# Router products moved into the recurrence, routing tables turned by VectorE, narrow bias products, second band addition on GpSimd

### What does this kernel compute?

```python
h = patches @ tok_w.T + tok_b                       # 128 images x 16 patches, width 128
x = layernorm(h)
q, k, v = split_heads(x @ qkv_w.T)                  # 8 heads of 16
for ws in (9, 17):                                  # two windows over |n - m| <= ws // 2
    out += softmax(where(dist <= ws // 2, q @ k.T / 4, -max)) @ v
h = h + (out / 2) @ proj_w.T + proj_b
x = layernorm(h)
logits = x @ router_w + router_b                    # 8 experts, the best 2 of each token
rw = softmax(top_2(logits))
for each choice k and expert e:                     # an LSTM over the 128 images
    for s in range(128):                            # tokens that were not chosen enter as zeros
        gates = (mask * x)[s] @ Wi + h_e @ Wh + b
        c_e = sigmoid(f) * c_e + sigmoid(i) * tanh(g);  h_e = sigmoid(o) * tanh(c_e)
        y[s] += mask * rw * (h_e @ Wo + bo)
h = h + y
```

### What was edited?

- In the second round the router's eight products no longer stand ahead of the first step; each stands alone in one of steps 1 to 8, and two warming products take their old place. Logits are added after steps 4 and 8, and the second table's chain runs from step 9 instead of step 1.
- A table is turned by one VectorE transpose (32x32 blocks, so four groups of 32 rows) instead of eight TensorE transposes and ScalarE copies. GpSimd makes the masks from it.
- Each product with the output bias becomes four of 32 rows and 32 columns. The bias is loaded four times.
- The tables in HBM hold two images side by side, each stored by four DMAs, so the reads of `mst` and `cst_s` in a step are strided.
- The second, wider band addition of each round is done by GpSimd into another buffer as soon as the scores are summed. GpSimd's addition of the first bias rows comes later.

```diff
-ROUTE_EXP = 13
+ROUTE_FROM = 9
+ROUTE_EXP = ROUTE_FROM + 12
+ROUTE_STORE = ROUTE_EXP + 12
...
-            def turn_routing(n, dst):
-                for t in range(ROW_TILES):
-                    m = pe.transpose(dst[:, t * P:(t + 1) * P], ck[:, n * ROW_TILES + t, :], ident)
-                m.then_inc(pair["ck_tr"][n % STREAMS], 1)
+            def bias_product(dst, t, stop):
+                for j in range(4):
+                    rows = slice(32 * j, 32 * j + 32)
+                    m = pe.matmul(dst[rows], ckT[rows, t, :], bo2[rows, :], start=True, stop=stop)
+                return m
+            def route(z, t):
+                return pe.matmul(router_bank[z][:, t * EXPERTS:(t + 1) * EXPERTS],
+                                 B[z]["xnT"][:, t * P:(t + 1) * P], rw_sb[:, :], start=True, stop=True)
...
                     for g in range(2):
                         from_inputs(g, 0, 0, alone=True)
-                for z in range(STREAMS):
-                    pe.wait_ge(pair["xn2T_ready"][z], i + 1)
-                    for t in range(ROW_TILES):
-                        m = pe.matmul(router_bank[z][:, t * EXPERTS:(t + 1) * EXPERTS],
-                                      B[z]["xnT"][:, t * P:(t + 1) * P], rw_sb[:, :], start=True, stop=True)
-                    m.then_inc(pair["router_ready"][z], 1)
+                    warm_up(0, 3, 2)
+                else:
+                    for z in range(STREAMS):
+                        pe.wait_ge(pair["xn2T_ready"][z], i + 1)
+                        for t in range(ROW_TILES):
+                            m = route(z, t)
+                        m.then_inc(pair["router_ready"][z], 1)
...
-                pe.matmul(y_bank[t % 2], ckT_all[:, t * P:(t + 1) * P], bo2[:, :], start=True, stop=False)
+                if t == LATE_BIAS:
+                    pe.wait_ge(S["ckT_ready"], 2)
+                bias_product(y_bank[t % 2], t, False)
...
-                for n in (2, 3):
-                    if s == TABLES[n]:
-                        pe.wait_ge(S["ck_ready"], 2)
-                        pe.wait_ge(S["y_ready"], n - 1)
-                        turn_routing(n, quads[1][0:4 * EXPERTS, n, :])
+                if 1 <= s <= STREAMS * ROW_TILES:
+                    z, t = (s - 1) // ROW_TILES, (s - 1) % ROW_TILES
+                    m = route(z, t)
+                    if t == ROW_TILES - 1:
+                        m.then_inc(pair["router_ready"][z], 1)
...
-                for n in (2, 3):
-                    if s == TABLES[n] + 1:
-                        copy_weights(n, quads[1][0:4 * EXPERTS, n, :])
-                    if s == TABLES[n] + 2:
-                        copy_masks(n, quads[1][0:4 * EXPERTS, n, :])
...
+                dve.transpose(ckT[:, tiles, :].rearrange("p t n -> p (t n)"),
+                              ck[:, tiles, :].rearrange("p t n -> p (t n)")).then_inc(S["ckT_ready"], 1)
...
-                    one(z, lambda z: tt(keys(B[z]["s_b"]), keys(B[z]["s_a"]), band, ALU.add))
-                    one(z, lambda z: dve.tensor_reduce(small(z, 0, 32), keys(B[z]["s_b"]), AX_X, ALU.max))
-                    one(z, lambda z: tt(keys(B[z]["s_b"]), keys(B[z]["s_b"]), per_row(z, 0), ALU.subtract),
+                    if w == 0:
+                        one(z, lambda z: tt(keys(B[z]["s_b"]), keys(B[z]["s_a"]), band(0), ALU.add))
+                    src = B[z]["xn_f" if w else "s_b"]
+                    one(z, lambda z: dve.tensor_reduce(small(z, 0, 32), keys(src), AX_X, ALU.max),
+                        "banded" if w else None)
+                    one(z, lambda z: tt(keys(B[z]["s_b"]), keys(src), per_row(z, 0), ALU.subtract),
                         None, (2, w + 1), "shifted")
...
-                both(lambda z: tt(logits[:, bass.ds((i * STREAMS + z) * ROW_TILES, ROW_TILES)],
-                                  router_bank[z].rearrange("p (t e) -> p t e", e=EXPERTS),
-                                  rb_sb[:, :].unsqueeze(1).to_broadcast([P, ROW_TILES, EXPERTS]), ALU.add),
-                     "router_ready")
+                if not last:
+                    for z in range(STREAMS):
+                        add_logits(z, i)
...
-                dve.tensor_tensor(hc[:, cols(g)], turned[g][:, 0:P],
-                                  cst_s[:, half, in_half * SEQ + g * HALF:in_half * SEQ + (g + 1) * HALF],
-                                  ALU.mult).then_inc(pair["hc_done"][g], 1)
+                c_s = cst_s[:, half, :].rearrange("p (k i b) -> p i k b", i=2, b=PATCHES)[:, in_half, 8 * g:8 * g + 8]
+                dve.tensor_tensor(hc[:, cols(g)].rearrange("p (k b) -> p k b", b=PATCHES),
+                                  turned[g][:, 0:P].rearrange("p (k b) -> p k b", b=PATCHES), c_s, ALU.mult
+                                  ).then_inc(pair["hc_done"][g], 1)
...
+                if s in (ROW_TILES, 2 * ROW_TILES):
+                    add_logits(s // ROW_TILES - 1, ROUNDS - 1)
+                if ROUTE_FROM <= s < ROUTE_EXP or s >= ROUTE_EXP + 2:
                     next(second, None)
...
+            def wide_band(i):
+                for z in range(STREAMS):
+                    pool.wait_ge(pair["summed"][z], i + 1)
+                    pool.tensor_tensor(B[z]["xn_f"].rearrange("p (r k) -> p r k", k=PATCHES),
+                                       B[z]["s_a"].rearrange("p (r k) -> p r k", k=PATCHES), band(1), ALU.add
+                                       ).then_inc(pair["banded"][z], 1)
+            def cast_masks(i):
+                tiles = slice(i * TILES // ROUNDS, (i + 1) * TILES // ROUNDS)
+                pool.wait_ge(S["ckT_ready"], i + 1)
+                pool.tensor_scalar(maskT[:, tiles, :], ckT[:, tiles, :], 2.0, None, ALU.mult
+                                   ).then_inc(S["maskT_ready"], 1)
...
+            wide_band(0)
...
-            pool.memset(ckT_all, 0.0).then_inc(S["ckT_cleared"], 1)
+            cast_masks(0)
+            wide_band(1)
+            pool.wait_ge(pair["axT_ready"][1], ROUNDS)
```

More of the change, by code:

```diff
@@ L29 @@
 RSTD_SCALE = 0.375 * P ** 0.5
-LINKS = 72
+LINKS = 66
 BIG = 3.0e38
@@ L147, in vit_moe_lstm_kernel @@
-        scr_c = nc.dram_tensor("scr_c", [IMAGES, 16, PATCHES], F32).ap()
-        scr_m = nc.dram_tensor("scr_m", [IMAGES, 16, PATCHES], F16).ap()
+        ckT = upper[:, 4 * P:8 * P].rearrange("p (t n) -> p t n", t=TILES)
+        maskT = upper[:, 8 * P:10 * P].bitcast(F16).rearrange("p (t n) -> p t n", t=TILES)
+        mst = upper[:, 10 * P:14 * P].bitcast(F16).rearrange("p (h n) -> p h n", h=2)
+        cst_s = upper[:, 14 * P:14 * P + 4 * SEQ].rearrange("p (h n) -> p h n", h=2)
+        lg = upper[:, 22 * P:22 * P + 3 * TILES // ROUNDS * EXPERTS].rearrange("p (n t e) -> p n t e", n=3, e=EXPERTS)
@@ L150, in vit_moe_lstm_kernel @@
+        scr_c = nc.dram_tensor("scr_c", [IMAGES // 2, 16, 2 * PATCHES], F32).ap()
+        scr_m = nc.dram_tensor("scr_m", [IMAGES // 2, 16, 2 * PATCHES], F16).ap()
         names = """const_in tok_w_in w_small_in w_out_in w_in_in w_hid_in bias_in diff_ready
             cell_ready sum_ready sums_ready power_done scale_ready high_ready w_low ones_ready dve_done routed gap_ready gexp_ready ck_ready zeroed xT_ready
-            xm_ready bias_cleared ckT_cleared bias_psum bias_copied bias_added y_psum y_ready y_out""".split()
+            xm_ready bias_cleared ckT_ready maskT_ready c_stored m_stored logits_ready bias_psum bias_copied bias_added y_psum y_ready y_out""".split()
@@ L166, in head_parts, with band @@
                     B[z]["oT"].rearrange("p (t j q) -> p j t q", t=ROW_TILES, j=4))
+        def band(w):
+            return cst[:, C_BAND + w * PATCHES:C_BAND + (w + 1) * PATCHES].unsqueeze(1).to_broadcast([P, 32, PATCHES])
         block = ctx.enter_context(nc.Block())
@@ L216, in store_tile, with store_routing @@
                 sp.dma_start(out_v[:, t:t + 1, :], h2[:, t:t + 1, :]).then_inc(S["y_out"], 16)
[L218 to L225, removed]
+            def store_routing(i):
+                tiles = slice(i * TILES // ROUNDS, (i + 1) * TILES // ROUNDS)
+                for ready, scr, src, at, stored in (("ckT_ready", scr_c, ckT, 0, "c_stored"),
+                                                    ("maskT_ready", scr_m, maskT, 16, "m_stored")):
+                    sp.wait_ge(S[ready], i + 1)
+                    for j in range(4):
+                        pairs = scr.rearrange("(t j) k n -> j k t n", j=4)[j, :, tiles]
+                        sp.dma_start(pairs, src[32 * j + at:32 * j + at + 16, tiles, :]).then_inc(S[stored], 16)
             store_routing(0)
-            store_routing(1)
-            sp.wait_ge(pair["m_stored"][0], 16)
+            sp.wait_ge(S["m_stored"], 64)
             for half in range(2):
                 load_masks(half, half)
-            sp.wait_ge(pair["c_stored"][0], 16)
+            sp.wait_ge(S["c_stored"], 64)
             for half in range(2):
@@ L238, in _ @@
                     n, half = s // 2 + 2, s // 2 % 2
```

(55 more changed lines are left out.)

31 lines of the change are left out of this document (7 added, 24 removed).

### Where does the old version spend its time?

One profiled execution on the slowest core, in us unless ns is written; L12 is line 12 of the kernel. 1 busy time (PEld: TensorE's weight loads), 2 busy tenths in 40 slices (PEclk: granted clock), 3 DMA queues, 4 the chain that ended last, 5 costly groups with the idle time before them and its releaser, 6 DMA issues.

```text
span 628.0 us, 19846 instructions
## 1 busy us (share of the span) xinstructions
PE 582.6 (93%) x7960; PEld 241.2 (38%) x7960; DVE 489.8 (78%) x1694; ACT 372.5 (59%) x1119; POOL 117.9 (19%) x293
## 2 busy tenths in 40 slices
PE   5886797579999999999999999999999999999997
PEld 2342465244333333333333333433333333333334
DVE  0558689985888887788888888888888888888884
ACT  0233756424666666666666666666666666666663
POOL 1371000200111211111211121121112111211121
PEclk9888668676999999999999999999999999999998
DMA  8950000200122212121222121111222111112210
GB/s 294 386 211 2 2 1 6 53 2 10 57 59 63 55 53 59 53 60 53 56 60 70 60 53 56 53 57 54 64 65 59 52 56 53 57 53 67 66 52 10
DMA packets 34251, 41.63 MB, mean 66 GB/s; under 512 B 7256, under 2 KB 19816, under 8 KB 34160
## 3 DMA queue, kind: packets, MB, share of 16 engines
q1 hardware_dynamic: 34160, 40.37, 20.9%
HBM read 39.12 MB, written 1.25 MB: 64 GB/s over the span
## 4 chain that ended last, share of the span: by engine, by line
PE 81%; DVE 12%; issue 4%; ACT 2%; DMA 1%; SPq 0%; DVEq 0%
PE quad L312 30%; PE quad L420 26%; PE quad L430 12%; PE quad L446 5%; PE quad L281 2%; DVE mix L782 2%; DVE work L782 1%; PE quad L388 1%; PE quad L381 1%; PE quad L403 1%; DVE mix L787 1%; DVE bn L806 1%; DVE work L934 1%; DMA work<-in_patches_dram 1%; ACT work L601 1%
## 5 line engine op out<-in xcount | busy, mean ns | idle before, releaser
L312 PE MATMUL quad<-w,xm 128*32 128x512 f16 x3072 | 258.3, 385 | 0.0
L601 ACT ACTIVATE work<-quad 128x384 f32<-128x384 f32 (+1 forms) x512 | 182.0, 382 | 50.7 <-PE quad L420 50.6
L420 PE MATMUL quad<-w,h 128*32 128x512 f16 x3048 | 211.2, 381 | 0.6
L1047 POOL TENSOR_TENSOR mix<-hc 128x64 f32<-128x64 f32 x256 | 90.3, 353 | 415.9 <-DVE hc L967 403.3
L934 DVE SCALAR_TENSOR_TENSOR work<-work 128x256 f32<-128x256 f32 x256 | 109.4, 427 | 72.0 <-ACT work L601 71.7
L606 ACT ACTIVATE work<-work 128x128 f32<-128x128 f32 x256 | 79.9, 312 | 100.2 <-DVE work L941 100.1
L420 PEld LDWEIGHTS quad<-w,h 128*32 128x32 f16 x3048 | 58.6, 94 | 131.9 <-DVE h L957 73.9
L430 PE MATMUL quad<-cst,work 128*128 128x128 f32 x256 | 84.3, 329 | 5.7 <-DVE work L951 3.1
L312 PEld LDWEIGHTS quad<-w,xm 128*32 128x32 f16 x3072 | 69.7, 95 | 47.3 <-issue 1.9
L430 PEld LDWEIGHTS quad<-cst,work 128*128 128x128 f32 x256 | 35.6, 139 | 123.6 <-DVE work L951 120.4
L951 DVE SCALAR_TENSOR_TENSOR work<-work 128x128 f32<-128x128 f32 x256 | 74.7, 292 | 6.5 <-ACT work L606 1.1
(11 more groups left out here) (142 smaller groups left out, 331.9 us busy)
## 6 DMA issues: line engine op xcount, KB each, us to landing
mix<-scr_c SPq DMA_DIRECT2D x64, 256.0 KB, 3.2
mix<-scr_m SPq DMA_DIRECT2D x64, 128.0 KB, 3.3
work<-in_patches_dram SPq DMA_DIRECT2D x4, 768.0 KB, 10.1
mix<-in_patches_dram SPq DMA_DIRECT2D x4, 768.0 KB, 11.3
w<-in_w_in_dram SPq DMA_DIRECT2D x1, 2048.0 KB, 13.2
mix<-in_w_in_dram SPq DMA_DIRECT2D x1, 2048.0 KB, 18.3
w<-in_w_hid_dram SPq DMA_DIRECT2D x1, 2048.0 KB, 19.1
out_dram<-h SPq DMA_DIRECT2D x16, 64.0 KB, 3.0
```

The lines of the kernel that those rows point to most:

```text
L312: m = pe.matmul(gates(g, par)[32 * q:32 * q + 32], xm[:, par, part, 32 * e:32 * e + 32], w16[:, e, w, :], start=n == 0, stop=alone and n == 2)
L420: m = pe.matmul(gates(g, par)[32 * q:32 * q + 32], h16[:, 1 - par, part, 32 * e:32 * e + 32], w16[:, e, w, :], start=False, stop=n == 2)
L601: act.activation(gt[:, g, gates], gate_bank[g][par][:, gates], ACT.Tanh, scale=unscaled).then_inc(pair[ready][g], 1)
L1047: pool.tensor_tensor(ring[:, 4 * g:4 * g + 4, at:at + PATCHES], by_choice[:, :, 0, :], by_choice[:, :, 1, :], ALU.add).then_inc(pair["mixe ...
```

### How fast was the old version?

| what | value |
|---|---|
| time, median of 3 runs | 627.53 us (625.41 to 630.54) |
| the profiled execution's own time | 629.96 us |
| its span in the profile | 628.0 us |
| TensorE busy | 582.6 us, 93% of the span |
| VectorE busy | 489.8 us, 78% |
| ScalarE busy | 372.5 us, 59% |
| GpSimd busy | 117.9 us, 19% |
| chain that ended last | TensorE 81%, VectorE 12%, ScalarE 2%, DMA 1% |
| mean granted TensorE clock | 0.948 of full speed |

### Faster or slower?

New time over old: 0.9837, so faster.

The changed kernel takes 616.11 us (median of 9 runs, 614.42 to 622.35); the kernel before takes 626.11 us beside it (9 runs, 624.72 to 630.54). The ratio is 0.9837, with a 95% interval of 0.9803 to 0.987: 10 us or 1.6% faster.

A forecast was written before the change was run, and what follows sets the result against it. The prediction took the kernel from about 140 us on as a loop that TensorE fills, with gains where it is held up: 2 + 2.5 + 1.9 - 0.4 = 6 us, 627.5 - 6 = 621.5 us, range 617.5 to 626.5 us.

The forecast's parts named there:

- the start of the recurrence: Step 0 of the second round: without waiting for the logits it starts 3.8 us sooner, about 2 us kept after TensorE's half clock.
- the turning of the tables: Near steps 22 and 28: the long steps lose 1.25 us each time; without TensorE's transposes and copies 2.5 us come back.
- the band: Wider band addition in both rounds: 3.5 us leave VectorE, 0.8 us per round given back, leaving 1.9 us.
- VectorE's transpose of the tables: Second round: the table's transpose on VectorE costs about 0.4 us.
- GpSimd's additions: Both rounds: running beside other VectorE work they stretch it, an estimated 0.8 us given back per round.
- the narrow bias products: Products with the output bias: said to change nothing that could be priced.
- The router's products: Steps 1 to 8, which have no output product: one short product more in each should cost little.
- The strided table reads: VectorE's input and weighting multiplications: strongest way to slower, 0.1 us a step over 128 steps giving about 634 us.

### Why was the prediction wrong?

**The outcome.** The kernel became 10.0 us faster (626.11 to 616.11 us), and 6 us were forecast: 2 us from the start of the recurrence, 2.5 us from the turning of the tables and 1.9 us from the band, less 0.4 us for VectorE's transpose of the tables. The largest part of the gain is the start: VectorE no longer waits for the logits ahead of step 0, 3.6 us. The step of the forecast that failed most is that GpSimd's own old work stood in it at nothing: the memset that the change drops is worth 1.4 us in the stage where it ran and about 2.1 us with the stage after it, and the addition of the bias rows, which the change delays, another 1.08 us of VectorE's time. The start was sized 1.6 us too small.

By the means of the stages over eight traces (the kernel before, the changed kernel twice, and five kernels with one part put back or made alone), with and without each part, the gain is: 3.6 us at the start of the recurrence (12.0 us with the logits ahead of step 0, 8.4 us with them late); 2.1 us from GpSimd's memset, gone from beside VectorE (1.4 us at the second stream's transposes, 0.7 us in the stage after them); 1.3 us in the first round's softmax and 1.2 us in the second's, from the band and the later bias rows; 1.9 us in the steps. That makes 10.1 us. These are estimates: each kernel but the changed one has one trace, and the two traces of the changed kernel differ by up to 1.1 us in a single one of these stages. The 0.7 us are the least sure: the router's first eight instructions of the first round took 1.66 to 1.72 us in the three traces with the memset and 0.96 to 1.47 us in the five without. The granted clock falls to 1.2 GHz near there in all eight traces, before these instructions or as they start with the memset (near 79.3 us in the kernel before, where they start at 80.42 us) and later without it (near 75.4 us in the changed kernel, where they start at 74.53 us).

**The start, forecast at 2 us: right mechanism, too small.** It was said that VectorE's wait for the logits held step 0 for 3.8 us and that half of it would be lost again to TensorE's low clock. VectorE did begin step 0 0.1 us after the gates, where it had waited 4.0 us. But the low clock was not a given. In the kernel before the granted clock fell to 1.2 GHz at about 141 us and stayed there for some 10 us, in which TensorE idled 1.3 us for VectorE. With the router put back alone it stayed low for some 7 us, with 1.4 us idle. With the logits late, four of six traces show no fall there and two show one of about 3 us. So the slow stretch was shorter in every trace in which VectorE had been released; that TensorE's idling kept the clock low in the two others is likely, but no run tests it by itself. The clock also sets the size of the wait: the router's sixteen instructions took 3.5 us at 1.2 GHz in the kernel before and 1.9 us at 2.4 GHz with the router put back alone, where VectorE waited 1.45 us. Two kernels whose clock fell at the same place, a little after 137 us, and which both have the router's products ahead of step 0, take 10.89 us with the logits ahead and 9.33 us with them late: 1.6 us for the wait itself. The rest of the 3.6 us goes with the clock and differs from trace to trace. The kernel before, windows of the trace (columns: busy times, then granted clock, DMA share, GB/s):

```profile
140.00:142.00 2.00, 2.00 (x26) 0.85 (x25) 1.35 (x4) 1.97 (x4) 0.00 (x0) 0.69 0.09 25
...
146.00:148.00 2.00, 0.74 (x6) 0.24 (x6) 1.27 (x5) 0.69 (x2) 0.00 (x0) 0.50 0.00 0
...
150.00:152.00 2.00, 1.96 (x25) 0.62 (x21) 0.75 (x3) 0.94 (x3) 0.00 (x0) 0.75 0.03 8
```

TensorE is busy for only 0.74 of 2 us at 146 to 148 us, at half the clock, and the clock is whole again only after 150 us. Undoing the move alone in the changed kernel gave 621.98 us (620.74 us without the two longest of ten runs); making it alone in the kernel before gave 624.48 us, from 626.51 us. By the times the move is thus worth 2 to 6 us. What the move itself needs is only the late logits: with the router's products left ahead of step 0 and the logits added after steps 4 and 8, VectorE began step 0 at 135.49 us, 0.1 us after the gates and with no wait for the router, and the kernel took 618.10 us.

**GpSimd's own work, not in the forecast: the largest miss.** The change drops a 1.9 us memset on GpSimd and delays its addition of the bias rows. Both looked free, on an engine off the path, and both stretched VectorE, which was on it: four normalizations took 2.52 us beside the memset and 1.10 us without it; two-input additions took up to 1.75 us beside the bias rows and 0.69 us alone. Putting just these two back in the changed kernel cost 2.1 us in time (618.93 against 616.79 us, medians of five and four runs whose intervals overlap), 1.4 us at the transposes, and 1.08 us in VectorE's part of the second softmax (18.11 against 17.03 us). The Trainium skill, in "SBUF — State Buffer", section "Who interferes with whom", says that VectorE shares a port pair with GpSimd and contends for it in its two-port mode, and with two inputs in SBUF only against a GpSimd instruction that reads SBUF. The trace agrees for the bias rows: beside them the additions grow, and the reduction, with one input, stays at 0.67 us. The normalization has one input and suffers from a memset, which reads nothing; by that section it would have to be in the two-port mode, and no row here tells the mode.

**The band, forecast at 1.9 us net: half the cost given back, and the row behind the estimate misread.** 3.5 us were expected to leave VectorE and 1.6 us to come back, because GpSimd's additions would stretch other work as a row of the trace before seemed to show, in which one such addition took 1.69 us while GpSimd was adding and another took 0.61 us. That row's excess came from the bias rows: with the band back on VectorE and the bias rows still late the same addition took 0.69 us. In the second round the band is worth 1.07 us and the bias rows 1.08 us of VectorE's time, 2.2 us together (19.23 to 17.03 us from its first sum to the first turning of the attention weights). Two additions of 0.72 us from start to start left VectorE there, and GpSimd's band stretched two subtractions from 0.69 to 0.97 and 0.92 us, so it gives back about 0.4 us, half of the 0.8 us expected. In the first round VectorE's same part takes 18.98 us with the band on GpSimd and 19.99 us with it put back. Of the 2.2 us, 0.44 us went to the table's transpose, as forecast at 0.4 us. A further part was lost to TensorE's warming instructions: in the kernel before they ended 0.9 us ahead of VectorE's part, in the two traces of the changed kernel 0.4 and 1.2 us after it. No term of the sum stood for that.

**The turning, forecast at 2.5 us: right, and partly spent again.** The four long steps near steps 22 and 28, where TensorE turned the second table, are gone, 2.4 us; with the router's move made alone, where TensorE still turned the tables, they were there, at 1.24 and 1.15 us more for two pairs of steps. But the narrow bias products, on which no price was put, cost 0.13 us in each of the eight steps that have one, 1.0 us in all. GpSimd's starts at such a step, in the kernel before and in the changed kernel:

```profile
408.58 0.79 POOL L1047 TENSOR_TENSOR mix<-hc 128x64 f32<-128x64 f32 x2 [2.86 <-DVE hc L967]
412.46 0.79 POOL L1047 TENSOR_TENSOR mix<-hc 128x64 f32<-128x64 f32 x2 [3.09 <-DVE hc L967]
```

```profile
422.56 0.79 POOL L1068 TENSOR_TENSOR mix<-hc 128x64 f32<-128x64 f32 x2 [2.87 <-DVE hc L968]
426.57 0.79 POOL L1068 TENSOR_TENSOR mix<-hc 128x64 f32<-128x64 f32 x2 [3.22 <-DVE hc L968]
```

The step takes 3.88 us with one wide product and 4.01 us with four narrow ones, against 3.66 us without.

**What was right.** The router's products cost nothing in steps 1 to 8, which stay at 3.66 us. The strided table reads, named as the strongest way to a slower kernel, did nothing: the input multiplication takes 419 ns (418 ns before) and the weighting 282 ns in both.

**What stays open.** The band put back alone made 4.3 us by the medians of few runs, whose intervals overlap with the changed kernel's, and its stages account for about 2 us. The steps are 1.9 us shorter by the means, of which the turning and the narrow products explain 1.4 us. The runs of either kernel spread by 6 to 8 us, and the traces by 5 us up to the second embedding alone, where GpSimd's first subtractions, which wait for a weight transfer, meet VectorE's first normalization in some traces and not in others; no kernel here controlled that.

### What carries over to other kernels?

Before pricing an engine as idle, look at what runs beside the engine that sets the pace: the same VectorE line at two sizes in one trace (0.69 and 1.75 us) is a sign that GpSimd or another neighbour holds it, and moving that neighbour by a few us is a gain by itself. A result that is needed much later, like these logits, should not be consumed in program order on the engine that the next stage waits for; here moving the consumer took the wait away, and the producer could have stayed. And where a clock is seen low in one trace, see whether it is low in others too, and what idled there, before counting it as a cost that will remain.

### What did the runs show of the hardware?

- A GpSimd memset, which reads nothing, stretched VectorE's one-input normalization of SBUF data from 1.10 to 2.52 us for four of them.
- With the same code there, the granted clock near step 0 fell to 1.2 GHz in one trace and not in three others (9.47 us for the stretch against 7.94 us). The Trainium skill, in "TensorE: Matmul & The Clock Gate", section "What's actually happening", says that the window in which the chip watches TensorE is free-running, so that the point of change varies between runs. The four traces fit that; no run here shows the window itself.
- Four products of 32 rows and 32 columns made a step 0.13 us longer than one of 128 by 128 did (4.01 against 3.88 us), although no two of them share input rows or output rows.
